# Stage D's layer normalization moved from ScalarE and VectorE to GpSimd

### What does this kernel compute?

```python
def _layernorm(x, axis=-1, eps=1e-05):
    m = jnp.mean(x, axis=axis, keepdims=True)
    v = jnp.var(x, axis=axis, keepdims=True)
    return (x - m) / jnp.sqrt(v + eps)
...
x = x + _L0_xattn_ref(_layernorm(x, axis=-1), ctx_1024, ctx_1024, ...)      # stage A
x = x + _L0_ffn_ref(_layernorm(x, axis=-1), ...)                            # stage B
x = x + _L1_xattn_ref(ctx_1024, _layernorm(x, axis=-1), ...)                # stage C
x = x + _L1_ffn_ref(_layernorm(x, axis=-1), L1_ffn_W_r, L1_ffn_W_k, ...)    # stage D
```

### Which lines change?

GpSimd computes the normalized tiles itself, right behind its rstd, as (x - mean) * rstd with mean and rstd as columns of one number for each partition. ScalarE's `d_norm` and VectorE's `d_shift` are gone. VectorE may overwrite a group's mean when the tiles are normalized, where it waited for the shift before.

```diff
--- before.py
+++ after.py
@@ -513,6 +513,15 @@
                     pool.wait_ge(normed_ready[D_], TPG * g)
                 pool.tensor_tensor(rstd[D_][:, :], var_eps[D_][:, :], half_power[:, :], ALU.pow).then_inc(rstd_ready[D_], 1)
 
+            def d_norm(g):
+
+                pool.wait_ge(rstd_ready[D_], g + 1)
+                if started(g):
+                    pool.wait_ge(x4_in_psum, g)
+                for j in range(TPG):
+                    pool.tensor_scalar(normed[D_][:, j, :], x_all[:, g, j, :], mv[D_][:, j, 0:1], rstd[D_][:, j:j + 1], ALU.subtract, ALU.mult)\
+                        .then_inc(normed_ready[D_], 1)
+
             def v_center(g):
 
                 pool.wait_ge(v_mean_ready, g + 1)
@@ -614,6 +623,8 @@
                     c_weigh(i - 27)
                 if works(i, 28):
                     d_rstd(i - 28)
+                if works(i, 28):
+                    d_norm(i - 28)
                 if works(i, 23):
                     b_clamp(i - 23)
                 if works(i, 26):
@@ -824,15 +835,6 @@
                 if started(g):
                     act.wait_ge(win_in_psum, g)
                 act.copy(att_t[:, :, :], att_ps).then_inc(att_t_ready, 1)
-
-            def d_norm(g):
-
-                act.wait_ge(shift_ready[D_], g + 1)
-                if started(g):
-                    act.wait_ge(x4_in_psum, g)
-                for j in range(TPG):
-                    act.activation(normed[D_][:, j, :], x_all[:, g, j, :], ACT.Identity, bias=shift[D_][:, j:j + 1],
-                                   scale=rstd[D_][:, j:j + 1]).then_inc(normed_ready[D_], 1)
 
             def d_copies(g):
 
@@ -878,8 +880,6 @@
                     b_abs(i - 22)
                 for g in fronts(i, 18):
                     kw_copy(g)
-                if works(i, 27):
-                    d_norm(i - 27)
                 if works(i, 25):
                     c_outside(i - 25)
                 if i == 17:
@@ -1286,17 +1286,9 @@
                     dve.bn_stats(stats[D_][:, j, :], x_all[:, g, j, :]).then_inc(stats_done[D_], 1)
                 dve.wait_ge(stats_done[D_], TPG * g + TPG)
                 if started(g):
-                    dve.wait_ge(shift_ready[D_], g)
+                    dve.wait_ge(normed_ready[D_], TPG * g)
                 for j in range(TPG):
                     dve.bn_aggr(mv[D_][:, j, :], stats[D_][:, j, :]).then_inc(mean_ready[D_], 1)
-
-            def d_shift(g):
-
-                dve.wait_ge(rstd_ready[D_], g + 1)
-                if started(g):
-                    dve.wait_ge(normed_ready[D_], TPG * g)
-                dve.scalar_tensor_tensor(out=shift[D_][:, :], in0=mv[D_][:, :, 0], scalar=-1.0, in1=rstd[D_][:, :], op0=ALU.mult,
-                                         op1=ALU.mult).then_inc(shift_ready[D_], 1)
 
             def d_mix(g):
 
@@ -1374,8 +1366,6 @@
                     h_spread(i - 19)
                 if works(i, 24):
                     c_pos(i - 24)
-                if works(i, 26):
-                    d_shift(i - 26)
                 if works(i, 19):
                     h_newton(i - 19)
 
```

### What did one profiled run look like?

One profiled execution on the slowest core, in us unless ns is written; L12 is line 12 of the kernel. 1 busy time (PEld: TensorE's weight loads), 2 busy tenths in 40 slices (PEclk: granted clock), 3 DMA queues, 4 the chain that ended last, 5 costly groups with the idle time before them and its releaser, 6 DMA issues.

```text
span 475.5 us, 13079 instructions
## 1 busy us (share of the span) xinstructions
PE 361.2 (76%) x4454; PEld 262.2 (55%) x4454; DVE 329.7 (69%) x1288; ACT 289.6 (61%) x705; POOL 247.6 (52%) x372
## 2 busy tenths in 40 slices
PE   0240267979488996979999869999999798887654
PEld 0130135563346774857868556876776586666434
DVE  2210752742486788998999799999999957877530
ACT  0430145444163587677989655887887879887730
POOL 4630031333053867457577455878777766654321
PEclk9999996665575799597999995999999979999995
DMA  4894000000001000000000000300000000000110
GB/s 126 230 290 102 1 13 3 2 13 2 3 2 24 4 5 3 2 15 12 5 4 1 4 1 12 92 13 26 24 3 23 26 0 23 25 23 22 36 34 22
DMA packets 31779, 15.13 MB, mean 32 GB/s; under 512 B 4731, under 2 KB 31714, under 8 KB 31714
## 3 DMA queue, kind: packets, MB, share of 16 engines
q1 hardware_dynamic: 31714, 14.30, 11.6%
HBM read 8.85 MB, written 4.19 MB: 27 GB/s over the span
## 4 chain that ended last, share of the span: by engine, by line
DVE 31%; PE 30%; issue 14%; SPq 13%; ACT 7%; POOL 2%; DMA 1%; POOLq 0%; DVEq 0%; ACTq 0%
SPq L366 6%; PE banks L1442 3%; PE banks L1515 3%; PE banks L1524 3%; SPq L356 3%; DVE pos_fl L1237 2%; SPq L355 2%; PE banks L1409 2%; PE banks L1620 2%; PE banks L1418 2%; DVE stats_c L1205 2%; PE banks L1463 2%; PE banks L1572 2%; DMA gate_rows<-gate_cols 1%; DVE h_excess L1137 1%
## 5 line engine op out<-in xcount | busy, mean ns | idle before, releaser
L1418 PE MATMUL banks<-ident,normed_a 128*128 128x128 f32 x64 | 15.0, 378 | 42.7 <-ACT normed_a L657 24.1
L587 POOL TENSOR_TENSOR k_act<-k_relu 128x512 f32<-128x512 f32 x16 | 16.7, 1042 | 38.3 <-ACT k_relu L853 38.3
L1418 PEld LDWEIGHTS banks<-ident,normed_a 128*128 128x128 f32 x64 | 9.9, 188 | 48.1 <-issue 25.7
L1005 DVE SCALAR_TENSOR_TENSOR neg_abs<-gate_rows 128x64 f32<-128x64 f32 (+1 forms) x5 | 1.1, 223 | 45.6 <-DMA gate_rows<-gate_cols 38.0
L1463 PE MATMUL banks<-q_t,ctx_t 32*64 32x64 f32 x1024 | 32.2, 240 | 0.0
L1463 PEld LDWEIGHTS banks<-q_t,ctx_t 32*64 32x64 f32 x1024 | 29.8, 148 | 4.0 <-issue 4.0
L593 POOL TENSOR_TENSOR x_all<-x_all,y 128x512 f32<-128x512 f32 x16 | 20.2, 1265 | 18.4 <-DVE y L1313 18.4
L1629 PE MATMUL banks<-w_mix,x_now 128*128 128x128 f32 x128 | 27.9, 302 | 2.1 <-ACT k_relu L853 2.1
L522 POOL TENSOR_TENSOR v_aug<-ctx_all,v_mean 128x512 f32<-128x512 f32 x16 | 16.8, 1048 | 23.1 <-PE banks L1524 23.1
L1620 PE MATMUL banks<-x_k,w_t 128*128 128x512 f32 x32 | 19.5, 694 | 11.9 <-DVE x_k L1304 11.7
L534 POOL TENSOR_TENSOR h_s<-h_n,head_scale 128x512 f32<-128x512 f32 x16 | 20.3, 1272 | 15.6 <-DVE h_n L1160 15.6
(11 more groups left out here) (208 smaller groups left out, 1198.2 us busy)
## 6 DMA issues: line engine op xcount, KB each, us to landing
x_all<-in_x_dram SPq DMA_DIRECT2D x16, 256.0 KB, 5.4
ctx_all<-in_ctx_dram SPq DMA_DIRECT2D x16, 256.0 KB, 5.5
out_dram<-x_all SPq DMA_DIRECT2D x16, 256.0 KB, 2.3
gate_rows<-gate_cols SPq DMA_DIRECT2D x128, 2.0 KB
group_parts<-parts SPq DMA_DIRECT2D x48, 20.0 KB, 1.8
w_raw<-in_L_ffn_weight_fp_dram SPq DMA_DIRECT2D x1, 64.0 KB
w_raw<-in_L_xattn_W_a_dram SPq DMA_DIRECT2D x1, 64.0 KB
w_raw<-in_L_ffn_W_r_dram SPq DMA_DIRECT2D x1, 64.0 KB
```

Of the source, the lines that this page charges most:

```text
L1418: last = pe.transpose(bank_q[:, P * j:P * j + P], normed_a[g % 2][:, j, :], ident[:, :])
```

### How fast was the old version?

| | |
|---|---|
| time, median of 2 runs | 480.61 us (473.66 to 487.56) |
| profiled execution: time, span | 477.63 us, 475.5 us |
| TensorE matmul busy | 361.2 us (76%) |
| VectorE busy | 329.7 us (69%) |
| ScalarE busy | 289.6 us (61%) |
| GpSimd busy | 247.6 us (52%) |
| ScalarE's stage D normalization (line 834) | 64 operations, 26.3 us, idle before them 2.6 us |
| VectorE's shift of stage D (line 1298) | 16 operations, 164 ns in the median |
| chain that ended last | VectorE 31%, TensorE 30%, issue 14%, DMA queue 13%, ScalarE 7%, GpSimd 2% |

### What did the forecast say?

With the pipeline full, TensorE and then VectorE were taken as the bound. About 1 us from the missing shift and 1.7 us in the drain made about 3 us less: likeliest 477.5 us, within 469 to 487.

### Faster or slower?

New time over old: 1.052, so slower.

| | before | after |
|---|---|---|
| time, median | 479.33 us of 10 runs (473.66 to 487.56) | 503.83 us of 11 runs (498.45 to 505.85) |
| ratio after to before | | 1.052, 95% interval 1.046 to 1.058: slower |
| GpSimd busy in the profile | 247.6 us | 299.2 us |
| ScalarE busy | 289.6 us | 265.4 us |
| VectorE busy | 329.7 us | 320.8 us |

Executions more than 1.5% above the fastest of their kernel are left out of all ratios: the profiled one after (508.55 us, span 506.8) is among them, and so are two in the experiments that took twice the usual time (1014.19 and 1015.22 us). That profile is read here for what waits for what and for the length of single operations.

A forecast was written before the change was run, and what follows sets the result against it.

The forecast's parts named there:

- the price of one operation: Normalization moved to GpSimd: one 128x128 operation estimated at 0.22 us, 0.9 us a group, 14 us in all.
- the room in GpSimd's queue: Just before the head scaling GpSimd idles 15.6 us over 16 groups, so delays there should mostly be over.
- the drain: Last groups: normalization 2.25 us becomes about 0.95, ScalarE waits for the distance 0.6 us later; 1.7 us gained.
- The square-root steps of VectorE: VectorE beside the four short GpSimd operations: nothing lost; the missing shift wins 0.1 us a group, about 1 us.
- ScalarE's relief: ScalarE is relieved of 26 us but bounds neither stretch of the full pipeline.
- the way to the slower side: Two column operands make an operation 0.5 us; head scaling starts 1 us later in some 12 groups; about 492 us.

### Why was the prediction wrong?

Forecast was no change, 477.5 us within 469 to 487; the changed kernel took 503.83 against 479.33 us, a ratio of 1.052 (1.046 to 1.058).

**The main cause.** GpSimd's four operations take 3.18 us a group (4 x 794 ns) and stand in its in-order queue ahead of the clamp, the distance, the centering, the head scaling and the additions; from 363 to 408 us this queue is nearly the whole chain that ended last. With the kernel as before and only these four added, into a tile that nothing reads, the time was 500.54 us (ratio 1.044, 1.034 to 1.054), though ScalarE still made the normalized tiles. With the same four at the same place as minimum and maximum, 294 ns each, it was 487.08 us (ratio 1.017, 1.008 to 1.026). In the full stretch (mean of the three steps from group 5 to 8) the groups were 17.45 us apart before, 18.09 with 1.08 us of such work a group on GpSimd, 18.48 with 2.09 (one operation of 128x512), and 19.52 with the four of subtract and multiply added to the kernel before.

**The step that failed first: the price of one operation.** It was put at 0.22 us by the elements of the clamp (618 ns for 128x512), and measures 794 ns. The clamp was the nearest row by engine and instruction but not by arithmetic. Minimum and maximum take (618 - 294) / 384 = 0.84 ns a column of the tile; subtract and multiply, with mean and rstd as column operands, take 3.38 ns, by one operation of 128x512 at 2091 ns against 794 for 128x128. The two columns as operands, which were suspected, cost only 75 ns each in an operation of 128x128 (644, 719 and 794 ns with none, one and two). The fixed part was too small as well: the 65 ns that the forecast added to the 155 of the elements come from no run, while 294 - 128 x 0.84 leaves about 186 ns for minimum and maximum. The Trainium skill, page "GPSIMD Engine Reference", section "Engine selection", says that an operation of one input runs "roughly line-rate" on GpSimd. The clamp bears that out: its 618 ns for 128x512 are about what VectorE's multiplication `h_n` of that size takes, 0.69 us. Subtract with multiply, at 3.38 ns a column, does not, and here the measurement decides.

**The second: the room in GpSimd's queue.** 15.6 us of idle time before the head scaling, over 16 groups, were taken as room of about 1 us for each group of stage D. By stretches, the kernel before has (groups of GpSimd up to 217 us, when stage D has not begun)

```profile
L534 POOL TENSOR_TENSOR h_s<-h_n,head_scale 128x512 f32<-128x512 f32 x7 | 8.9, 1275 | 12.2 <-DVE h_n L1160 12.2
```

and from 217 us on

```profile
L534 POOL TENSOR_TENSOR h_s<-h_n,head_scale 128x512 f32<-128x512 f32 x9 | 11.4, 1269 | 3.4 <-DVE h_n L1160 3.4
```

So 12.2 of the 15.6 us lie in the filling; beside stage D there are 3.4 us for nine groups, 0.38 a group. After the change the nine have none left, and all 12.2 of the filling are still there. Even operations of 294 ns (17.2 us busy in all, 1.08 a group) overran this room, and the kernel with them was 1.7% slower where 0.6% faster was forecast; so the price is not the only step that failed.

**The third: the drain.** A gain of 1.7 us over three groups was forecast, since the normalization left ScalarE's part of the chain. These three steps, from group 12 to 15, took 38.83 us in the trace after and 30.56 before, and 35.93 with the four operations only added: the distance on GpSimd comes behind the four now and ScalarE waits 3.35 us for it, so from rstd to ScalarE's copy of stage C's transposed tiles it is 5.84 us in place of 4.14. The wait was seen, but sized with the small operation; and with operations of 294 ns the three steps still took 31.04 us, no gain.

**What held.** The square-root steps of VectorE lost nothing: after the change a group's run from 365.87 to 367.70 us, 1.83 us, and before from 353.69 to 356.99, 3.30; with minimum and maximum they take 3.38 (356.72 to 360.10). There it is another VectorE operation that loses, the comparison `pos_gt`, held for 0.95 us beside the head scaling in place of 0.29, which the forecast did not look at. ScalarE's relief was worth nothing, as forecast. And the way to the slower side was named, 0.5 us an operation and about 492 us, by a later start of the head scaling and the additions; it was given too little chance, its size was short by 0.29 us an operation, and its reason, the two column operands, accounts for only 150 of the 794 ns.

**TensorE's clock** is lower in the trace after, 0.826 granted on average against 0.876 before. It does not order the times: after, a run of 498.45 us had 0.801 and one of 505.19 us 0.835; before, runs at 0.813 and 0.820 took 482.19 and 483.02 us. At the clock of after the kernel before stays 15 us below the fastest run of after, so the clock, as the mean of a run, is at most a small part.

Open is which of subtract and multiply makes the operation slow, since only the pair was tried.

### What carries over to other kernels?

Take the price of a moved operation from a row of the same engine with the same arithmetic, not only the same instruction and shape; where the profile has none, measure one operation before the move. Idle time of an engine is room only in the stretch where the new work will stand, so split it by stretches before it is spent. An engine at half of the span in the average can still have an in-order queue with no slack in the full stretch, and work put ahead in it delays all that follows, other stages too.

### What did the runs show that was not expected?

- GpSimd's two-step operation on 128x128 with two numbers: 644 ns for subtract and multiply, 294 ns for minimum and maximum.
- The slow pair hardly holds VectorE. Beside the four 794-ns operations the square-root steps after the change took 0.16 to 0.18 us each but for two (0.23 and 0.32); here the timeline of GpSimd and VectorE:

```profile
365.40 3.19 POOL L522 TENSOR_SCALAR normed_d<-x_all,mv_d,rstd_d 128x128 f32<-128x128 f32 x4
...
366.07 0.18 DVE L1135 TENSOR_TENSOR h_square<-h_seed 128x16 f32<-128x16 f32 x1
...
366.28 0.17 DVE L1137 TENSOR_TENSOR h_excess<-h_square,h_var 128x16 f32<-128x16 f32 x1
...
367.17 0.32 DVE L1147 SCALAR_TENSOR_TENSOR h_slope<-h_square,h_var 128x16 f32<-128x16 f32 x1
```

  Beside the centering, a GpSimd operation of two tensors (354.82 to 355.87 us), `h_excess` took 0.98 us before the change (from 354.93). The Trainium skill, page "GPSIMD Engine Reference", section "Specifications", has GpSimd share its SBUF interfaces with VectorE, with contention for VectorE instructions in a 2-port performance mode or with two SBUF inputs. The 0.95 us of `pos_gt`, which has two such inputs, beside the head scaling agree with that. The 0.17 us of `h_excess`, with two such inputs as well, beside the subtract and multiply show that it depends on the GpSimd operation too; here the measurement decides.
- What VectorE loses beside a GpSimd operation depends on when the two start. `pos_gt` took 0.29 us when it started 1.00 us after the head scaling (the kernel before), and 0.95 us when it started 0.34 us after it (the kernel with minimum and maximum): 0.66 us a group, without any change to either operation.
